# Reciprocal deviations of the recurrent stage: ScalarE's square root, VectorE's reciprocal and one Newton step in place of GpSimd's power

**Profile.** One profiled execution on the slowest core, in us unless ns is written; L12 is line 12 of the kernel. 1 busy time (PEld: TensorE's weight loads), 2 busy tenths in 40 slices (PEclk: granted clock), 3 DMA queues, 4 the chain that ended last, 5 costly groups with the idle time before them and its releaser, 6 DMA issues. The chain is left out here.

```text
span 4516.6 us, 45281 instructions
## 1 busy us (share of the span) xinstructions
PE 3837.0 (85%) x15488; PEld 1838.0 (41%) x15488; DVE 2782.5 (62%) x4013; ACT 1468.5 (33%) x3068; POOL 1876.8 (42%) x1503
## 2 busy tenths in 40 slices
PE   6988889578888979888888976669999999889988
PEld 3544545233333333333333332234544544544543
DVE  4776868358886777677787778515703821840660
ACT  5675858112211211121111211114612720731550
POOL 1020110249877768687777777613102202201310
PEclk9999999788898979989898977779999999999999
DMA  5041240110011110101111110133113213212311
GB/s 140 10 91 38 62 77 5 67 47 36 21 38 56 56 66 28 64 22 46 47 47 56 38 56 19 38 144 99 47 61 110 57 52 116 58 58 82 82 46 37
DMA packets 89637, 261.58 MB, mean 58 GB/s; under 512 B 14272, under 2 KB 37696, under 8 KB 72512
## 3 DMA queue, kind: packets, MB, share of 16 engines
q1 hardware_dynamic: 68960, 211.72, 14.7%
q0 software_dynamic: 18432, 37.77, 3.6%
q10 hardware_dynamic: 2016, 9.19, 0.5%
HBM read 208.83 MB, written 49.81 MB: 57 GB/s over the span
## 5 line engine op out<-in xcount | busy, mean ns | idle before, releaser
L1365 POOL TENSOR_TENSOR rw_S<-rw_S,rw_recept 128x512 f32<-128x512 f32 x512 | 727.1, 1434 | 355.5 <-DVE rw_S L1110 314.0
L1110 DVE TENSOR_TENSOR_SCAN rw_S<-rw_decay,rw_s,rw_kv 128x512 f32<-128x512 f32 x512 | 831.3, 1647 | 9.1
L1034 PE MATMUL psum<-rw_xf,rw_w 128*128 128x512 f32 x1280 | 609.3, 626 | 6.5 <-DVE rw_xf L1160 4.7
L482 ACT ACTIVATE l_p<-l_nz,l_nmax 128x512 f32<-128x512 f32 x512 | 365.8, 717 | 67.0 <-DVE l_nmax L425 65.5
L1865 ACT ACTIVATE l_p<-l_nz,l_nmax 128x1024 f32<-128x1024 f32 x256 | 294.5, 1150 | 263.1 <-DVE l_nmax L1785 253.1
L1034 PEld LDWEIGHTS psum<-rw_xf,rw_w 128*128 128x128 f32 x1280 | 246.9, 200 | 320.5 <-issue 306.0
L303 PE MATMUL psum<-ident,l_p 128*128 128x128 f32 x2048 | 322.7, 282 | 48.0 <-ACT l_pT L471 44.2
L1104 DVE TENSOR_TENSOR rw_kv<-psum,rw_key 128x1024 f32<-128x1024 f32 x256 | 312.3, 1220 | 66.9 <-PE psum L958 57.6
L1643 PE MATMUL psum<-ident,l_p 128*128 128x128 f32 x2048 | 318.1, 287 | 40.6 <-ACT l_wv L1855 15.7
L1900 POOL TENSOR_TENSOR l_parts<-l_part,l_parts 128x512 fp32r<-128x512 f32 x48 | 60.7, 1265 | 685.4 <-ACT l_parts L1848 685.4
L958 PE MATMUL psum<-rw_value_parts,rw_pick 32*128 32x512 f32 x1024 | 211.4, 495 | 150.8 <-DVE rw_kv L1104 145.9
(11 more groups left out here) (198 smaller groups left out, 6194.8 us busy)
## 6 DMA issues: line engine op xcount, KB each, us to landing
rw_w<-in_rw_w SPq DMA_DIRECT2D x64, 1024.0 KB, 4.8
l_stack<-k_parts POOLq DMA_DIRECT2D x192, 128.0 KB, 2.6
k_parts<-l_parts SPq DMA_DIRECT2D x32, 512.0 KB, 2.8
l_part<-in_l_m SPq DMA_DIRECT2D x32, 512.0 KB, 3.3
l_qs<-q_parts SPq DMA_DIRECT2D x96, 128.0 KB, 4.5
l_stack<-q_parts POOLq DMA_DIRECT2D x192, 64.0 KB, 2.4
rw_xf<-x_scratch SPq DMA_DIRECT2D x8, 1024.0 KB, 6.9
rw_x<-x_scratch SPq DMA_DIRECT2D x8, 1024.0 KB, 4.8
```

The costliest lines, as they stand in the source:

```text
L482: act_.activation(pr[:, N % (3 * LT), :], nz[:, N % 3, :], ACT.Exp, scale=-1.0, bias=nmax[:, n:n + 1], accum_out=den[:, n:n + 1]).then_inc ...
L1034: mm = pe_.matmul(ps, weight[:, k, m * P:(m + 1) * P], x[:, k, :], start=k == 0, stop=k == CT - 1)
L1110: dve_.tensor_tensor_scan(S[:, T % SLOTS, 1:L + 1], side["decay"][:, g, :], kvb[:, T % 2, :], s0[:, item % B, g, j:j + 1], ALU.mult, ALU.a ...
L1365: pool_.tensor_tensor(S[:, T % SLOTS, 0:L], S[:, T % SLOTS, 0:L], sides[item % 2]["recept"][:, g, :], ALU.mult).then_inc(sem["rS_ready"], 1)
```

**Starting point.**

| | before |
|---|---|
| median of 3 runs | 4519.09 us (4514.76 to 4521.05) |
| the profiled execution's own time | 4518.37 us |
| span of the profile | 4516.6 us |
| busy, TensorE (PE) | 3837.0 us, 85% |
| busy, VectorE (DVE) | 2782.5 us, 62% |
| busy, GpSimd (POOL) | 1876.8 us, 42% |
| busy, ScalarE (ACT) | 1468.5 us, 33% |

**Reference program.**

```python
def step(s, inp):                       # scanned over the 512 tokens
    k_l, v_l, w_l, r_l = inp
    a = k_l[..., :, None] * v_l[..., None, :]
    out = jnp.einsum('bhs,bhst->bht', r_l, faaaa * a + s)
    s_new = a + w_l[..., None] * s
    return (s_new, out)
...
gm = jnp.mean(y, axis=-1, keepdims=True)             # over the 16 channels of a head
gv = jnp.mean((y - gm) ** 2, axis=-1, keepdims=True)
y = ((y - gm) * jax.lax.rsqrt(gv + EPS)).reshape(B, L, C) * gn_w + gn_b
x = x + y * g @ Wo.T
```

**Patch.** RSTD moves from GpSimd to ScalarE and VectorE. ScalarE's variance step now also takes the square root. VectorE takes the reciprocal of that, and three more small operations are one Newton step on it with the variance. The tile `rstd` grows from two to four planes, TURN_R reads the last of them, and `exponent` is cut to the four columns that the remaining power (of the layer norms) uses.

```diff
+        rstd = sb("rw_rstd", [P, 4, LT * HPT])
...
-                    mm = pe_.transpose(ps[0:LT * HPT, 0:P], rstd[:, 1, :], ident[:, :])
+                    mm = pe_.transpose(ps[0:LT * HPT, 0:P], rstd[:, 3, :], ident[:, :])
... (VectorE's group)
+                if step == RSTD:
+                    v, y, u, out = rstd[:, 0, :], rstd[:, 1, :], rstd[:, 2, :], rstd[:, 3, :]
+                    dve_.wait_ge(sem["std_ready"], counts("rstd_ready", item, g))
+                    if item or g:
+                        before = item * CT + g - 1
+                        dve_.wait_ge(sem["ring_mm"], counts("ring_mm", "group", before // CT, before % CT, TURN_R))
+                    chain.step(dve_.reciprocal(y, y))
+                    chain.settle()
+                    chain.step(dve_.scalar_tensor_tensor(u, y, -0.5, y, ALU.mult, ALU.mult))
+                    chain.settle()
+                    chain.step(dve_.tensor_tensor(u, u, v, ALU.mult))
+                    chain.settle()
+                    dve_.scalar_tensor_tensor(out, u, 1.5, y, ALU.add, ALU.mult).then_inc(sem["rstd_ready"], 1)
... (ScalarE's group_variance, behind the copy that writes rstd[:, 0, :])
+                act_.wait_ge(sem["ring_act"], counts("ring_act", *e))
+                act_.activation(rstd[:, 1, :], rstd[:, 0, :], ACT.Sqrt).then_inc(sem["std_ready"], 1)
... (GpSimd's group)
-                elif step == RSTD:
-                    pool_.wait_ge(sem["ring_act"], counts("ring_act", "group", item, g, VAR))
-                    if item or g:
-                        before = item * CT + g - 1
-                        pool_.wait_ge(sem["ring_mm"], counts("ring_mm", "group", before // CT, before % CT, TURN_R))
-                    pool_.tensor_tensor(rstd[:, 1, :], rstd[:, 0, :], exponent[:, :], ALU.pow).then_inc(sem["rstd_ready"], 1)
```

More of the change, by code:

```diff
@@ L816, in rwkv @@
         rT = sb("rw_rT", [LT * HPT, P])
-        rstd = sb("rw_rstd", [P, 2, LT * HPT])
+        rstd = sb("rw_rstd", [P, 4, LT * HPT])
         stats = sb("rw_stats", [P, LT, 6])
@@ L820, in rwkv @@
         nstd = sb("rw_nstd", [P, 2, LT])
-        exponent = sb("rw_exponent", [P, LT * HPT])
+        exponent = sb("rw_exponent", [P, LT])
         pick = sb("rw_pick", [P, 4, P], F32R)
@@ L853, in rwkv @@
         sem = Signals(nc, ctx, (
-            "dve_step", "pool_step", "pads_ready", "spread_mm", "read_mm", "ring_mm", "kv_ready", "state_ready", "rstd_ready",
+            "dve_step", "pool_step", "pads_ready", "spread_mm", "read_mm", "ring_mm", "kv_ready", "state_ready", "rstd_ready", "std_ready",
             "ring_dve", "norm_shifted", "norm_variance", "norm_rstd", "norm_scaled", "mix_ready", "s0_put", "hu_ready", "y_taken", "y_scaled", "ring_act", "decay_ready",
@@ L1115, in group @@
                 side = sides[item % 2]
-                if step == COEF:
+                if step == RSTD:
[11 more added lines that the diff above has]
+                    dve_.scalar_tensor_tensor(out, u, 1.5, y, ALU.add, ALU.mult).then_inc(sem["rstd_ready"], 1)
+                elif step == COEF:
                     tile = ("group", item, g, COEF)
@@ L1432, in norm_rstd @@
                     pool_.wait_ge(sem["norm_scaled"], counts("norm_rstd", where, item) - 1)
-                pool_.tensor_tensor(nstd[:, 1, :], nstd[:, 0, :], exponent[:, 0:LT], ALU.pow).then_inc(sem["norm_rstd"], 1)
+                pool_.tensor_tensor(nstd[:, 1, :], nstd[:, 0, :], exponent[:, :], ALU.pow).then_inc(sem["norm_rstd"], 1)
             for e in events:
```

**Predicted.** The prediction took TensorE's fixed order in the recurrent stage as the bound, its longest wait being for GpSimd's power. Its terms, 63 - 20 + 10, gave about 53 us less: 4466 us, range 4405 to 4515 us.

**After the run.** The edit saved 1.4% of the run time.

| | before | after |
|---|---|---|
| median of 4 runs each | 4518.21 us (4514.76 to 4521.05) | 4455.15 us (4453.9 to 4456.33) |
| ratio after/before | | 0.9862, 95% interval 0.9847 to 0.9876 |
| span of the profile | 4516.6 us | 4454.1 us |

The kernel became 63 us faster, where 53 us were forecast (4466 us, range 4405 to 4515 us). Three of the runs behind this document, one of them of the kernel before, took 8 to 12 ms; all times and ratios given are of the other runs.

The account below looks back on a forecast made before the run.

Parts of the forecast that it names:

- 63 - 20 = 43: TensorE in the recurrent stage: 63 us of waits regained, less 20 us of VectorE's added work counted as path.
- the sum: Whole kernel: 63 - 20 + 10, about 53 us less, the 10 us from fewer half-speed matmuls after pauses.
- The wait at the transpose nearly vanishes: TensorE's 157.3 us wait for GpSimd's power nearly goes, deviations being ready 3 to 4 us after the variances.
- The five waits of about 12 us are lost to VectorE: Some 62 us at TensorE's transpose not regained, as the spread directly behind it needs a late VectorE.
- Some 63 us come back from the other waits, and 10 us from fewer half-speed matmuls: TensorE: two thirds of the other 95 us of transpose waits, plus perhaps 10 us from fewer long pauses.
- VectorE's four operations are 1.2 us a group, 40 us in all, and half of that, 20 us, is path: VectorE's small dependent operations: 0.20 us between instructions, about 0.1 us work each; 20 of 40 us delay the kernel.
- ScalarE has room for up to two table loads a group: ScalarE's added root of about 0.2 us and up to two 1.28 us loads a group fit in.
- The strongest way to a loss: VectorE waits before its next scan; 3 us more every group, reaching TensorE, loses nearly 100 us: about 4562 us.

**Why the prediction was right, and where its terms were off.**

The main cause of the measured gain of 63 us is that TensorE, which goes through a fixed order, no longer stands at the transpose of the reciprocal deviations until a slow GpSimd power has come through GpSimd's queue. That wait fell from 157.3 to 21.4 us. With the transpose put two recurrent steps later in the order of the kernel before, and the power left as it was, the time fell by 46 us (ratio 0.9898); with the change made and the power still run on GpSimd for nothing, it stayed 46 us below the kernel before (ratio 0.9897). So about three quarters of the gain come with that wait alone. The last quarter, about 15 us, needs the power off GpSimd: VectorE waits 9.4 us for GpSimd's shifts instead of the 20.7 us with the power still run, and behind the last scan, where the program gains 8.6 us in all, no state product stands behind a power in GpSimd's queue (TensorE's wait for it 8.87 instead of 13.62 us).

By the profiles, TensorE's idle time between the first and the last scan fell by 43.3 us, where the forecast had 63 - 20 = 43, and the matmuls took 9.7 us less, where it had 10. The 8.6 us behind the last scan, for which the sum had no term, are most of the 11 us by which the prediction of 4466 us was too high.

- *The wait at the transpose nearly vanishes.* Right: 21.4 us are left, in 9 places. The time to get there was taken too short. From the start of the variances' copy the deviations are ready after 1.5 us where nothing is beside them (2851.99 to 2853.51 us) and after 5.5 us where GpSimd and VectorE are busy (1564.57 to 1570.10 us); the median of the 32 groups is 5.4 us, the longest 14.8 us, and 3 to 4 us were forecast. With the power the median was 11.4 us.
- *The five waits of about 12 us are lost to VectorE.* Right, and shown by three kernels: in the changed kernel 12.8 us became 3.60 us at the transpose and 9.13 us at the spread behind it; with the transpose merely later 12.67 us stood at the spread; with a multiply in the power's place 7.03 and 4.70 us. In all, 78 of the 136 us went to the wait for VectorE's key products (127.0 to 204.6 us).
- *Some 63 us come back from the other waits, and 10 us from fewer half-speed matmuls.* The first is borne out: with the power replaced by a cheap GpSimd multiply and nothing moved, TensorE's idle time between the first and the last scan fell by 63.9 us. That the second came out at 9.7 us is partly luck. The same matmuls took 2.5 us less with the multiply and 27.4 us less with the transpose merely later, so the term does not simply follow the waits that go.
- *VectorE's four operations are 1.2 us a group, 40 us in all, and half of that, 20 us, is path.* Both factors were off, in opposite directions. Alone, in the last group, the four take 1.03 us from the first start to the last end, near the forecast. On average they took 2.07 us a group, 66.2 us in all, since each of the last three took up to 1.2 us where a GpSimd product ran beside it, against 0.19 us alone. A smaller share of it was path: TensorE's idle time was some 20 us longer than with the cheap multiply, so the 20 us came out by luck, and as its matmuls took some 7 us less the kernel lost only about 10 us. Without the three operations of the Newton step (55.5 us busy) it was some 8 to 10 us faster, within overlapping intervals.
- *ScalarE has room for up to two table loads a group.* Right: 41 more loads of 1.28 us (56 instead of 15) put 53 us on ScalarE, which in the kernel before was busy for 335 of 1923 us between the first and the last scan.
- *The strongest way to a loss, VectorE waiting in its order for the root before its next scan.* The wait is there, but it is 20.8 us in all, 12 times, and 7.2 us of that in the last group where VectorE has nothing else to do, not 3 us in every group. The root is mostly ready when VectorE comes to it.

The Trainium skill, "SBUF — State Buffer", section "Who interferes with whom", calls the pair of ports shared by VectorE and GpSimd an exclusive lock. VectorE's small operations beside GpSimd's products agree with it (0.19 us alone, up to 1.19 us beside GpSimd products of 1.08 to 1.26 us). The power itself does not: while it ran on GpSimd in the kernel before, from 1673.42 to 1678.84 us in one group, VectorE's scans went on at full speed (two scans in 2.46 us, one in 1.28 us):

```profile
1674.03 2.46 DVE L1110 TENSOR_TENSOR_SCAN rw_S<-rw_decay,rw_s,rw_kv 128x512 f32<-128x512 f32 x2
1676.52 1.22 DVE L1104 TENSOR_TENSOR rw_kv<-psum,rw_key 128x1024 f32<-128x1024 f32 x1
1677.78 1.28 DVE L1110 TENSOR_TENSOR_SCAN rw_S<-rw_decay,rw_s,rw_kv 128x512 f32<-128x512 f32 x1
```

The same holds for all 32 powers of that trace: 40 scans lay wholly inside one and took at most 1.29 us, against a median of 1.28 us with GpSimd idle and 1.89 us beside its other operations. So the slow power did not slow VectorE's scans, and what was gained did not come from there.

**What to carry to other kernels.**

When an engine that follows a fixed order waits long for a small result, look first at where the consumer stands in that order: putting it two steps later, a change of one line, gave 46 us here, where rewriting the producer on two other engines gave 63 us. Before the whole wait is counted as gain, look at what the same engine would wait for next; here the key products of another engine took back 78 of 136 us. Work added to an engine that often waits anyway can cost far less than its busy time (here some 8 to 10 us for 55.5 us).

**What the runs showed of the hardware that was not expected.**

- A GpSimd power of 128x32 elements took 5.42 us and left VectorE's scans at 1.29 us or less, while GpSimd products of 128x512 (1.08 to 1.26 us) held VectorE's 128x32 operations for up to 1.19 us instead of 0.19 us. With the change made and the power still run on GpSimd for nothing, 43 of VectorE's third and fourth operations lay wholly inside a power and took 0.19 us each.
- Taking small operations out of VectorE came with longer others: without the Newton step one channel mix rose from 988 to 1112 ns on average, as in every trace without that step (1112 to 1133 ns), and the scans from 1642 to 1671 ns, though they took 1647 ns in the kernel before, without that step as well. Why is not shown.
- A switch of ScalarE's table cost 1.31 us from the end of the copy to the start of the root (1564.77 to 1566.08 us), of which the load is 1.28 us. The Trainium skill, "ScalarE: Activation LUTs", section "What ACT_TABLE_LOAD costs", gives about 1283 ns for the load, which the trace agrees with, and 2.66 us for the whole switch, which it does not show here.
